# Attention units in pairs: one turn for two units, with two sets of probabilities

## The chip, the cores and the metric

One NeuronCore of one Trainium2 chip runs the whole program in one launch. The metric is device time in microseconds, as the median of repeated runs. TensorE does matrix products and transpositions, ScalarE and VectorE work on tiles in SBUF and PSUM, GpSimd does element work on SBUF and issues the indirect transfers, and SyncE issues the other transfers.

## The reference

The input is x of 16 x 512 x 256. Everything is computed in float32.

```
xn  = layernorm(x)
q, k, v = xn Wq[h], xn Wk[h], xn Wv[h]          # 16 heads of 64
wei = softmax(causal(q k^T / 8))                 # 512 x 512 per batch and head
att = concat_h(wei v) Wo + bo
ffn = xn + mlp(xn, shared) + sum over the top 2 of 16 experts of value * mlp(xn, expert)
out = x + att + ffn                              # mlp(x) = (silu(x wg) * (x wu)) wd
```

## The kernel before

`stage_a` normalises x, makes the router's logits and splits the attention weights into high and low parts. Every product in float32 is made as three products of rounded parts (`PASSES`: high by high, low by high, high by low), so each intermediate result leaves PSUM twice: ScalarE writes its rounded high part, then VectorE subtracts that from the bank and writes the low part.

`stream` is the main part. A unit is one pair of heads of one batch: 128 units, eight to a batch. A step u of `STEPS` works on several units at once, in an order written out by hand for each engine:

- TensorE (loop at L844): the transpositions of unit u's normalised probabilities (L722, three fills called 3, 1 and 20 after the query blocks that they hold, two halves r each), the scores of unit u+1 (L733, the same three fills, a bank for each head), tick 0, the projections k (L695), v (L708) and q (L695) of unit u+2, the output projection of unit u-2 (L763, in every fourth group with the shared expert's down product L768), once a batch the shared expert's gate and up (L779), once a batch the transposition of the next batch's xn (L790), tick 1, and last the product of probabilities and values of unit u, `weigh` (L747).
- A tick works on three tiles of 256 routed rows, each at another stage: down product `dn` (L808), gate and up `gu` (L821), transposition `xt` (L831). There are 79 tiles and two ticks a step in steps 49 to 89.
- VectorE: `split_out` of the unit before (L1039), its three copies of transposed probabilities (L1010), eight maxima of the scores (L1017; the mask is added and the result is written to SBUF with the row's extreme as bias), `invert` (L1023), then the low parts (L1028, L1200, L1206), the v copy, the addition of the output projection (L1053), and from step 91 on the addition of gathered expert rows (`add_routed`, L1221). In steps 0 to 12 `route` stands in this queue too: it ranks the tokens by expert.
- ScalarE: `split_out`, three copies of transposed probabilities, eight exponentials (L890), and the high parts (L896, L945, L950), the expert's tanh (L941) and output `y` (L934).
- GpSimd: `normalise`, probabilities by the inverse of their sum (L1346), eight a unit, then the base rows, and the indirect transfers.

PSUM has eight banks, `d_bank`. `order(u)` lists the blocks of a step; the banks are dealt out in turn, and `take` makes TensorE wait until the block that held the bank eight places before has been read. SyncE's transfers are paced by the semaphores of finished TensorE blocks (`pace`).

One set of probabilities, `probs` of [128, 4, 2, 512], holds a unit. `probs_t`, `bias`, `total` and `inverse` are single, `ks`, `qs`, `v` and `out_t` double, `y` single.

## Time and profile before

| | |
|---|---|
| median of 3 runs | 1910.63 us (1910.23 to 1911.14) |
| profiled execution: its time | 1912.04 us |
| its span, first to last instruction | 1910.2 us |
| mean granted TensorE clock | 0.989 |
| TensorE busy | 1861.8 us, 97% |
| VectorE, ScalarE, GpSimd busy | 1393.5, 1228.0, 1006.9 us |
| time in the last chain on TensorE | 90% |

The page gives for each engine the time in which it was busy. TensorE's matmuls overlap each other, so a busy TensorE can still lose time between two matmuls: that is read from the distance of their starts. The timeline merges equal instructions in a row, and prints the start of the first and how many there are. Where a window cuts into a run of them, only those that end inside or behind its start are listed, which gives the start of a single one. A block's length is the distance from its start to the start of the next.

### The profile page before, as it was taken

What the parts mean: (1) busy time and instruction counts of PE and PEld (TensorE: products, weight loads), DVE (VectorE), ACT (ScalarE), POOL (GpSimd) and SP (SyncE); (2) the same over time, 40 slices, a digit from 0 to 9 for tenths busy, and PEclk for the clock granted to TensorE, in tenths of its full rate; (3) what the DMA queues carried; (4) which work ended last, traced back from release to release, by engine and by line L of the source; (5) the groups of instructions that cost most, each with busy time, mean ns of one, the idle gap of its engine ahead of it and who ended that gap; (6) DMA issues with size and microseconds to landing.
All of it is one profiled execution on the core that took longest, in us unless ns stands there. A gap on an engine that the chain in (4) does not pass through costs nothing.

```text
span 1910.2 us, 53274 instructions
## 1 busy us (share of the span) xinstructions
PE 1861.8 (97%) x20422; PEld 1690.2 (88%) x20422; DVE 1393.5 (73%) x4092; ACT 1228.0 (64%) x3354; POOL 1006.9 (53%) x1506
## 2 busy tenths in 40 slices
PE   5889999999999999999999999999999999999998
PEld 2479899999999998999999999999999999898987
DVE  7678877777777766667666676677667888788875
ACT  4556566766666665666666666666666666666664
POOL 0243447686777643343344343443435868676772
PEclk9889999999999999999999999999999999999999
DMA  9545322434343304545445445445422242323220
GB/s 269 205 145 188 128 76 98 150 114 150 116 135 114 126 27 149 173 148 171 163 167 172 145 161 191 147 145 194 152 82 79 90 121 87 117 68 117 71 66 17
DMA packets 158602, 249.91 MB, mean 131 GB/s; under 512 B 27280, under 2 KB 112528, under 8 KB 158352
## 3 DMA queue, kind: packets, MB, share of 16 engines
q1 hardware_dynamic: 134688, 150.79, 24.2%
q0 software_dynamic: 23664, 95.70, 15.4%
q8 instruction: 166, 2.72, 0.6%
q14 instruction: 84, 0.69, 0.1%
HBM read 151.54 MB, written 94.90 MB: 129 GB/s over the span
## 4 chain that ended last, share of the span: by engine, by line
PE 90%; DVE 2%; POOL 2%; issue 1%; ACT 0%; DMA 0%; POOLq 0%; DVEq 0%; SPq 0%
PE d_bank L695 19%; PE d_bank L747 15%; PE d_bank L733 13%; PE d_bank L722 11%; PE d_bank L763 9%; PE d_bank L708 9%; PE d_bank L821 6%; PE d_bank L808 3%; PE d_bank L779 2%; POOL d_probs L1346 1%; PE d_bank L831 1%; PE d_bank L768 1%; DVE d_probs L1017 1%; PE d_bank L790 0%; DVE d_probs_t L1010 0%
## 5 line engine op out<-in xcount | busy, mean ns | idle before, releaser
L1346 POOL TENSOR_SCALAR d_probs<-d_probs,d_inverse 128x512 f32<-128x512 f32 (+3 forms) x1024 | 556.8, 558 | 714.9 <-DVE d_inverse L1023 714.6
L890 ACT ACTIVATE d_probs<-d_probs,d_bias 128x512 f32<-128x512 f32 (+3 forms) x1024 | 562.6, 552 | 156.5 <-DVE d_bias L1017 156.5
L1017 DVE CUSTOM_DVE_ANT_0 d_probs<-d_bank,mask 128x512 f32<-128x512 f32 (+3 forms) x1024 | 430.2, 484 | 2.8 <-PE d_bank L733 2.2
L695 PE MATMUL d_bank<-d_xnt,wqk_all 128*128 128x512 f32 x1536 | 410.0, 402 | 0.6 <-PEq L146 0.6
L695 PEld LDWEIGHTS d_bank<-d_xnt,wqk_all 128*128 128x128 f32 x1536 | 272.3, 189 | 52.4 <-issue 0.7
L747 PE MATMUL d_bank<-d_probs_t,d_v 128*64 128x128 f32 x5120 | 307.8, 275 | 0.0
L747 PEld LDWEIGHTS d_bank<-d_probs_t,d_v 128*64 128x64 f32 x5120 | 276.9, 137 | 17.0 <-issue 5.2
L733 PE MATMUL d_bank<-d_ks,d_qs 64*128 64x512 f32 (+3 forms) x3072 | 277.6, 327 | 6.3 <-issue 4.8
L733 PEld LDWEIGHTS d_bank<-d_ks,d_qs 64*128 64x128 f32 x3072 | 246.6, 189 | 22.0 <-issue 5.5
L722 PEld LDWEIGHTS d_bank<-ident_r,d_probs_moved 64*128 64x128 f32 x5120 | 223.4, 136 | 33.4 <-issue 33.1
L722 PE MATMUL d_bank<-ident_r,d_probs_moved 64*128 64x64 f32 x5120 | 239.0, 245 | 9.8 <-POOL d_probs L1346 9.2
L1028 DVE TENSOR_TENSOR d_qs<-d_bank,d_qs 128x512 fp32r<-128x512 f32 x128 | 88.5, 691 | 199.8 <-ACT d_qs L896 199.8
L908 ACT ACTIVATE d_out_t<-d_bank 128x512 fp32r<-128x512 f32 x128 | 76.5, 597 | 241.0 <-PE d_bank L747 241.0
L883 ACT ACTIVATE d_probs_t<-d_bank 128x512 f32<-128x512 f32 (+1 forms) x384 | 188.3, 525 | 50.6 <-PE d_bank L722 36.9
L763 PEld LDWEIGHTS d_bank<-wo_all,d_out_t 128*128 128x128 f32 x1536 | 200.9, 190 | 12.2 <-issue 1.7
L1010 DVE COPY d_probs_t<-d_bank 128x512 f32<-128x512 f32 (+1 forms) x384 | 206.2, 591 | 5.6 <-PE d_bank L722 5.6
L763 PE MATMUL d_bank<-wo_all,d_out_t 128*128 128x256 f32 x1536 | 206.5, 281 | 1.5 <-DVE d_out_t L1039 1.5
L708 PEld LDWEIGHTS d_bank<-wv_all,d_xnt 128*128 128x128 f32 x1536 | 197.7, 189 | 10.8
L708 PE MATMUL d_bank<-wv_all,d_xnt 128*128 128x256 f32 x1536 | 199.7, 280 | 0.0
L890 ACT ACTIVATION_READ_ACCUMULATOR d_probs<-d_probs,d_bias 128x1 f32 x1024 | 193.5, 189 | 0.0
L1039 DVE TENSOR_TENSOR d_out_t<-d_bank,d_out_t 128x512 fp32r<-128x512 f32 x128 | 88.2, 689 | 105.6 <-ACT d_out_t L908 104.9
L1337 POOL DMA_INDIRECT d_rows<-routed_rows,slot x128 | 131.9, 1031 | 34.3 <-issue 34.2
(126 smaller groups left out, 2207.3 us busy)
## 6 DMA issues: line engine op xcount, KB each, us to landing
queued_rows<-d_zeros SPq DMA_DIRECT2D x79, 256.0 KB, 2.4
d_x<-queued_rows SPq DMA_DIRECT2D x79, 256.0 KB, 3.8
routed_rows<-d_y SPq DMA_DIRECT2D x79, 256.0 KB, 2.4
expert_rows<-d_w SPq DMA_DIRECT2D x32, 384.0 KB, 3.0
a_x_in<-in_L_attn_x SPq DMA_DIRECT2D x16, 512.0 KB, 8.0
xn_rows<-a_xn SPq DMA_DIRECT2D x16, 512.0 KB, 4.9
d_normal<-xn_rows SPq DMA_DIRECT2D x32, 256.0 KB
d_base<-in_L_attn_x SPq DMA_DIRECT2D x32, 256.0 KB, 3.1
```

What stands on the lines that cost most here:

```text
L695: last = pe.matmul(to[:, :], wqk[:, n % PAIRS, "qk".index(kind), wa, k, :], xnt[n // PAIRS % 2][:, xb, k, :], start=first, stop=(k == KD - ...
L708: last = pe.matmul(to[:, t * 2 * P:(t + 1) * 2 * P], xnt[b % 2][:, xa, k, tok * P:(tok + 1) * P], wv[:, wb, k, cols], start=(k == 0 and (x ...
L722: last = pe.transpose(to[r][:, off:off + DK].bitcast(F32R), moved[half(r), i, h, j * P:(j + 1) * P], ident[half(r), half(r)])
L733: last = pe.matmul(to[h][:, at * P:at * P + cols], qs[r][qa][half(h), i * P:(i + 1) * P], ks[r][kb][half(h), 0:cols], start=(n == 0), stop ...
L747: last = pe.matmul(to[half(h), i * P:(i + 1) * P], v[u // 2 % 2][:, j, col:col + DK], probs_t[fill][:, h, at + j, :], start=(j == 0), stop ...
L763: last = pe.matmul(to[:, s * D:(s + 1) * D], out_t[g % 2][oa][:, j, cols], wo[:, wb, g % 4 * GROUP + j, :], start=(j == 0 and n == 0), sto ...
L883: act.activation(probs_t[fill][:, :, :, half(0)], bank(f"t{fill}", u)[:, 0:2 * slots * DK].rearrange("p (h j n) -> p h j n", h=2, n=DK), A ...
L890: act.activation(part, part, ACT.Exp, bias=bias[:, i, h:h + 1], scale=-1.0, accum_out=total[which][:, at % 4:at % 4 + 1]).then_inc(exp_don ...
L1010: dve.tensor_copy(probs_t[fill][:, :, :, half(1)], bank(f"t{fill}", u, 1)[:, 0:2 * slots * DK].rearrange("p (h j n) -> p h j n", h=2, n=DK ...
L1017: dve.tensor_tensor_reduce(out=probs[:, i, h, 0:cols], in0=bank(f"s{fill}", u, h)[:, at * P:at * P + cols], in1=mask[:, T - cols:T], scale ...
L1337: pool.indirect_dma_start(out=rows[m % 4 // 2][:, m % 2 * 2 + n, :], out_offset=None, in_=dram["routed"][:, :], in_offset=bass.IndirectOff ...
L1346: pool.tensor_scalar(part, part, inverse[which][:, at % 4:at % 4 + 1], 1.0, ALU.mult, ALU.mult).then_inc(norm_done, 1)
```

## The change

The steps are taken in pairs, called turns: a = 2 x turn and b = a + 1. Each engine's loop is written out anew for a turn.

- TensorE: transpositions of a and of b, scores of the next pair (a+2, b+2), tick (a,0), k of unit a+4, v, output projection, tick (a,1), q of a+4, k of b+4, gate, tick (b,0), v, q of b+4, output projection, up, and so on, tick (b,1), `weigh` of a and of b. v belongs now to the pair in work, so its projection and use fall in the same turn, and one buffer holds it.
- Probabilities, `probs_t`, `bias`, `total` and `inverse` exist twice, for a and b. The probabilities are laid out without the gaps of the causal triangle (`PART_AT`, 2560 columns instead of 4096).
- `out_t` is single, `y` double, and `hid` lies in the low half of `hs`. In `stage_a` the staged weights lie elsewhere.
- One of the twelve copies of transposed probabilities in a turn moves from VectorE to ScalarE (`take_probs(20, b, 1)`).
- ScalarE puts a's eight exponentials, tick (a,0)'s y and tanh, b's four exponentials of (3,h) and (1,h), then the high parts of xt, k and hidden rows. VectorE does the maxima of both units in a row; `add_routed` of all items of the turn before stands behind `invert(31, b+2)`.
- GpSimd's normalisations, the ticks' weight gathers, the scatters and row gathers are ordered by turns too. SyncE's pace waits for other blocks. The routing's vector work is spread differently over the steps.

The core of the diff:

```diff
-        def order(u):
-            rows_part = ["t20", "t20", "s3", "s3", "s1", "s1"]
-            kinds = ["t3", "t3", "t1", "t1", *rows_part, "s20", "s20", 0, "k", "v", "gate", "q",
-                     "o", "up", "sum0", "sum1", "rank0", "rank1", "n0", "n1", 1, "w"]
+        def order(turn):
+            a, b = turn * 2, turn * 2 + 1
+            kinds = [("t3", a), ("t1", a), ("t20", a), ("t3", b), ("t1", b), ("t20", b),
+                     ("s3", a), ("s1", a), ("s20", a), ("s3", b), ("s1", b), ("s20", b),
+                     (0, a), ("k", a), ("v", a), ("o", a), (1, a), ("q", a), ("k", b), ("gate", b), (0, b), ("v", b),
+                     ("q", b), ("o", b), ("up", b), ("sum", b), ("rank", b), ("n", b), (1, b), ("w", a), ("w", b)]
...
+                for turn_of in TURNS:                      # TensorE
+                    a, b = turn_of * 2, turn_of * 2 + 1
+                    attends = 0 <= a < UNITS
                     if attends:
-                        transposes(3, u)
-                        transposes(1, u)
+                        for u in (a, b):
+                            transposes(3, u)
+                            transposes(1, u)
+                            transposes(20, u)
+                    if there("s3", a):
+                        for u in (a, b):
+                            scores(3, u)
+                            scores(1, u)
+                            scores(20, u)
+                    ticks(a, 0)
+                    if there("k", a):
+                        project("k", a)
+                    if there("v", a):
+                        project_v(a)
+                    if there("o", a):
+                        project_out(a)
+                    ticks(a, 1)
+                    if there("k", a):
+                        project("q", a)
+                        project("k", b)
+                    if there("gate", b):
+                        expand("gate", b)
+                    ticks(b, 0)
+                    if there("v", b):
+                        project_v(b)
+                    if there("k", b):
+                        project("q", b)
+                    if there("o", b):
+                        project_out(b)
...
+                    ticks(b, 1)
                     if attends:
-                        transposes(20, u)
...
+                        weigh(a)
+                        weigh(b)
...
+                    if attends:                            # ScalarE
+                        for u in (a, b):
+                            take_probs(3, u)
+                            take_probs(1, u)
+                            take_probs(20, u)
+                        take_probs(20, b, 1)
+                    if ahead:
+                        for i in (3, 1, 2, 0):
+                            exponential(i, 0, a + 2)
+                            exponential(i, 1, a + 2)
+                    n = tick(a, 0)
+                    if "dn" in n:
+                        take_y(n["dn"])
+                    if "gu" in n:
+                        slot_gate(n["gu"])
+                    if ahead:
+                        for i in (3, 1):
+                            exponential(i, 0, b + 2)
+                            exponential(i, 1, b + 2)
+                    if "xt" in n:
+                        split_xt(n["xt"])
+                    if there("k", a):
+                        split_projected("k", a)
+                    if "gu" in n:
+                        split_slots(n["gu"])
+                    if ahead:
+                        for i in (2, 0):
+                            exponential(i, 0, b + 2)
+                            exponential(i, 1, b + 2)
+                    if there("v", a):
+                        take_v(a)
...
+                    if ahead:                              # VectorE
+                        for i in (3, 1, 2, 0):
+                            maximum(i, 0, a)
+                            maximum(i, 1, a)
+                        maximum(3, 0, b)
+                        maximum(3, 1, b)
+                        invert(31, a + 2)
+                        for i in (1, 2, 0):
+                            maximum(i, 0, b)
+                            maximum(i, 1, b)
+                        invert(20, a + 2)
+                    route(a, 0)
+                    n = tick(a, 0)
+                    gated(n)
+                    if there("k", a):
+                        split_projected("k", a)
+                    if "gu" in n:
+                        split_slots(n["gu"])
+                    if ahead:
+                        invert(31, b + 2)
+                    for part in range(2):
+                        for m, item in enumerate(ITEMS):
+                            if item[0] // 2 == turn_of - 1:
+                                add_routed(m, part)
+                    if there("o", a):
+                        add_out(a)
...
+                    if there("v", b):
+                        take_v(b)
```

## Rows read from the trace of the kernel before

**Rows 1.** The page, part 1: busy time, share of the span, instructions of each engine.

```profile
PE 1861.8 (97%) x20422; PEld 1690.2 (88%) x20422; DVE 1393.5 (73%) x4092; ACT 1228.0 (64%) x3354; POOL 1006.9 (53%) x1506
```

**Rows 2.** Waits of TensorE over the span: total us, times, longest.

```profile
PE d_bank L722 <- POOL d_probs L1346: 9.2, 8, 2.8
```

**Rows 3.** Timeline of TensorE, one steady unit: start, busy us, instruction, count.

```profile
590.07 1.55 PE L763 MATMUL d_bank<-wo_all,d_out_t 128*128 128x256 f32 x12
591.54 2.40 PE L747 MATMUL d_bank<-d_probs_t,d_v 128*64 128x128 f32 x40
593.88 1.84 PE L722 MATMUL d_bank<-ident_r,d_probs_moved 64*128 64x64 f32 x40
595.55 2.12 PE L733 MATMUL d_bank<-d_ks,d_qs 64*128 64x512 f32 x24
597.60 1.65 PE L695 MATMUL d_bank<-d_xnt,wqk_all 128*128 128x512 f32 x6
599.09 1.55 PE L708 MATMUL d_bank<-wv_all,d_xnt 128*128 128x256 f32 x12
...
603.32 2.41 PE L747 MATMUL d_bank<-d_probs_t,d_v 128*64 128x128 f32 x40
```

**Rows 4.** The same timeline in narrow windows at the borders of blocks.

```profile
591.23 0.39 PE L763 MATMUL d_bank<-wo_all,d_out_t 128*128 128x256 f32 x2
...
591.71 2.25 PE L747 MATMUL d_bank<-d_probs_t,d_v 128*64 128x128 f32 x38
...
593.67 0.28 PE L747 MATMUL d_bank<-d_probs_t,d_v 128*64 128x128 f32 x2
...
595.88 1.79 PE L733 MATMUL d_bank<-d_ks,d_qs 64*128 64x512 f32 x22
...
597.40 0.27 PE L733 MATMUL d_bank<-d_ks,d_qs 64*128 64x128 f32 x2
...
597.94 1.31 PE L695 MATMUL d_bank<-d_xnt,wqk_all 128*128 128x512 f32 x5
```

**Rows 5.** Timeline at a first maximum that finds VectorE free.

```profile
209.85 1.67 PE L733 MATMUL d_bank<-d_ks,d_qs 64*128 64x512 f32 x15
...
210.88 0.69 DVE L1017 CUSTOM_DVE_ANT_0 d_probs<-d_bank,mask 128x512 f32<-128x512 f32 x1
```

**Rows 6.** The page's group of exponentials, and VectorE and ScalarE in a tile step's timeline.

```profile
L890 ACT ACTIVATE d_probs<-d_probs,d_bias 128x512 f32<-128x512 f32 (+3 forms) x1024 | 562.6, 552 | 156.5 <-DVE d_bias L1017 156.5
...
1001.13 0.68 DVE L1017 CUSTOM_DVE_ANT_0 d_probs<-d_bank,mask 128x512 f32<-128x512 f32 x1
...
1001.85 0.72 ACT L890 ACTIVATE d_probs<-d_probs,d_bias 128x512 f32<-128x512 f32 x1 [1.13 <-DVE d_bias L1017]
...
1003.99 0.29 DVE L1017 CUSTOM_DVE_ANT_0 d_probs<-d_bank,mask 128x128 f32<-128x128 f32 x1
...
1004.27 0.57 ACT L934 ACTIVATE d_y<-d_bank 128x512 f32<-128x512 f32 x1
...
1006.82 0.69 DVE L1028 TENSOR_TENSOR d_ks<-d_bank,d_ks 128x512 fp32r<-128x512 f32 x1 [0.20 <-ACT d_ks L896]
...
1007.42 0.53 DVE L1206 TENSOR_TENSOR d_slot_hs<-d_slot_hid,d_slot_hs 128x256 fp32r<-128x256 f32 x1
```

**Rows 7.** TensorE in the same timeline: down, gate and up, behind the tick k.

```profile
1001.97 0.98 PE L808 MATMUL d_bank<-d_w,d_slot_hs 128*128 128x256 f32 x6
...
1002.79 1.60 PE L821 MATMUL d_bank<-d_xt,d_w 128*128 128x256 f32 x12
...
1004.52 1.63 PE L695 MATMUL d_bank<-d_xnt,wqk_all 128*128 128x512 f32 x6
```

**Rows 8.** Timelines of VectorE and TensorE in late steps.

```profile
1503.57 2.46 DVE L1221 SCALAR_TENSOR_TENSOR d_acc<-d_rows,weight,d_acc 128x256 f32<-128x256 f32 x4
...
1505.96 0.68 DVE L1039 TENSOR_TENSOR d_out_t<-d_bank,d_out_t 128x512 fp32r<-128x512 f32 x1
...
1516.86 2.09 PE L722 MATMUL d_bank<-ident_r,d_probs_moved 64*128 64x64 f32 x40
```

More of the change, by code:

```diff
@@ L55 @@
 FIRST_SCATTER = 12
+PART_AT = {}
+for part_of in ((3, 0), (3, 1), (1, 0), (1, 1), (2, 0), (2, 1), (0, 0), (0, 1)):
+    PART_AT[part_of] = sum((i + 1) * P for i, _ in PART_AT)
+PROBS = 2 * sum(i + 1 for i in range(QT)) * P
 def gate_cols(k):
@@ L434, in stream @@
         y_ready, y_done = sem("y_ready"), sem("y_done")
[L435 removed]
+        y_stored = [sem(f"y_stored{r}") for r in range(2)]
         gathered = [sem(f"gathered{r}") for r in range(4)]
@@ L515, in stream @@
         banks, held, taken = {}, [None] * 8, 0
-        for u in STEPS:
-            for kind, r, t in order(u):
+        for turn_of in TURNS:
+            for kind, r, t in order(turn_of):
                 at = taken % 8
@@ L688, in project @@
                 def project(kind, u):
-                    to, n = take(kind, u), u + 2
+                    to, n = take(kind, u), u + 4
                     if n >= PAIRS:
@@ L1283, in _ @@
                         split_slots(n["gu"])
-                    for part in range(2):
-                        for m in done:
-                            add_routed(m, part)
-                    route(u, 1)
+                    if ahead:
+                        invert(20, b + 2)
+                    if there("k", a):
+                        split_projected("k", b)
+                    if there("gate", b):
+                        gate(b)
+                    route(b, 0)
+                    n = tick(b, 0)
@@ L1289, in _ @@
+                    if b in PACK_AT:
+                        split_pack(PACK_AT[b])
+                    if there("n0", b):
+                        split_normal(b)
+                    n = tick(b, 1)
+                    gated(n)
+                    if there("up", b):
+                        split_hidden(b)
+                    if "gu" in n:
+                        split_slots(n["gu"])
+                    route(b, 1)
+                    if attends:
+                        split_out(a)
             @block.gpsimd
@@ L1362, in _, with gather_ahead @@
                                    pattern=[[1, P]], channel_multiplier=-1).then_inc(made, 2)
-                for u in STEPS:
-                    b, k = (u + 2) // PAIRS, (u + 2) % PAIRS
-                    if there("s3", u):
+                def gather_ahead(u, part):
+                    n = TICKS.get((u, part))
+                    if n is not None and 1 <= n and n + 1 < SLOT_TILES:
+                        gather_weights(n + 1)
+                for turn_of in TURNS:
+                    a, b = turn_of * 2, turn_of * 2 + 1
+                    ahead = there("s3", a)
+                    if ahead:
+                        for i in (3, 1, 2, 0):
+                            for h in range(2):
+                                normalise(i, h, a + 2)
+                    gather_ahead(a, 0)
+                    if ahead:
@@ L1377, in _ @@
-                    if there("s20", u):
+                                normalise(i, h, b + 2)
+                    gather_ahead(a, 1)
+                    if ahead:
                         for i in (2, 0):
                             for h in range(2):
-                                normalise(i, h, u + 1)
-                    n = TICKS.get((u, 1))
-                    if n is not None and 1 <= n and n + 1 < SLOT_TILES:
-                        gather_weights(n + 1)
-                    if u in SCATTER_AT:
-                        for half_of in range(2):
-                            scatter(*SCATTER_AT[u], half_of)
@@ L1387, in _ @@
-                    for m, item in enumerate(ITEMS):
-                        if item[0] == u:
-                            gather_rows(m)
+                                normalise(i, h, b + 2)
+                    for u in (a, b):
+                        batch, k = (u + 2) // PAIRS, (u + 2) % PAIRS
+                        if 0 <= batch < B and k < QT:
+                            prepare(batch, k)
+                        if u == FIRST_TICK - 1:
+                            for t in range(2):
+                                gather_weights(t)
@@ L1416, in program @@
         keep["probs_at"] = nc.sbuf_base
-        keep["probs"] = sb("d_probs", [P, QT, 2, T])
+        keep["probs"] = [sb(f"d_probs{r}", [P, PROBS]) for r in range(2)]
         keep["wo_in"] = nc.alloc_sbuf_tensor_at("wo_in", [P, PAIRS, D], F32, offset=keep["probs_at"])
```

382 lines of the change are left out of this document (183 added, 199 removed).

## The prediction

> **What bounds the kernel now.** I read the page's busy line first: TensorE is busy 1861.8 us of the 1910.2 us span, 97% [rows 1]. Next the list of waits: the largest one behind the start-up, transpositions waiting for GpSimd's normalised probabilities, is 9.2 us in all [rows 2]. So the change has almost no idle TensorE time to win. What it can win lies inside the busy time, and that is seen only in the order of starts on TensorE. One unit of attention in the steady middle [rows 3] goes: transpositions at 593.88, scores at 595.55, then k, v, q and the output projection from 597.60 to 603.32 (5.72 us). The values products take 2.34 us (591.54 to 593.88). So t = 1.67, s = 2.05, four projections 5.72, w = 2.34: 11.78 us a unit. In a step with expert tiles each of the two ticks adds 2.55 us (1001.97 to 1004.52) [rows 7].
>
> **What the change removes: three borders between kinds of matmul, once per two units.** Starts inside the blocks [rows 4], each against the regular pitch of its own block:
> - projection to values: ten intervals from 590.07 to 591.23 are 0.12 each; two matmuls are left there and the next kind starts at 591.54, so the last is followed after 0.20 instead of 0.12 (+0.08); the first pair of w takes 0.17 (591.54 to 591.71) against 0.11 (18 pairs to 593.67) (+0.06);
> - values to transpositions: 593.67 to 593.88, 0.21 against 0.11 (+0.10);
> - transpositions to scores: the first pair of s takes 0.33 (595.55 to 595.88), where a 512 wide matmul's regular pitch is 0.23 (last point) (+0.10);
> - scores to projection: 597.40 to 597.60, 0.20 against 0.11 (+0.09), and the first k matmul 0.34 (597.60 to 597.94) against 0.23 (five intervals to 599.09 [rows 3]) (+0.11).
>
> Sum 0.54 us per unit. Two units as one save one such set per turn: 64 x 0.54 = 34.6 us. The upper end is 36. The lower end is 24: if the scores of b after those of a, or the values products, pay their slow first pair again.
> By the Trainium skill (TensorEngine Tiling (Array Packing), Key Properties) it is a change of tiling mode that drains TensorE. Between transpositions and scores the mode stays 64x128 and a first pair of 0.33 still shows; by the rule that 0.10 has another cause and may recur inside the pair of score blocks, and the saving would be 64 x 0.44 = 28 us, 6 us less. I keep the row.
>
> **What it adds 1: the first block behind the scores waits for a bank.** The eight banks go round by the written order. Now 24 banks (12 for t, 12 for s) are taken in a row, so the block behind the scores takes the bank of s20 of unit a, free only when VectorE has done all maxima of a but one. Before, that block took one of the transpositions' banks, long empty. Time from the turn's first transposition (T): t of a and b end at 3.33. The first maximum starts 1.03 behind the start of s (209.85 to 210.88) [rows 5], at 4.37. The (0,0) maximum starts 2.86 later (1001.13 to 1003.99) [rows 6] and is out after 0.29 and the accumulator's read, 7.55. TensorE wants the bank at 3.33 + 1.95 + 1.85 + 0.10 = 7.24. So it starts at 7.57: +0.33 in each of 63 turns, 20.8 us. Bounds 0.1 to 0.45 a turn (6 to 28 us), since it is a difference of two chains of 3 us.
>
> **2: tile ticks stand in ScalarE's queue behind both units' exponentials.** Steps 49 to 89, some 20 turns. ScalarE works its queue in order. Its exponential starts 0.72 behind the maximum (1001.13 to 1001.85), T 5.09. The four of (3,h) and (1,h) of a take 2.42 (1001.85 to 1004.27); all eight of a unit 562.6 / 128 = 4.40, so the other four 1.98 [rows 6]: 9.49. The old tile's y (0.57 long, the next starts 0.1 before its end): 9.96. The tile's tanh needs gate/up: TensorE dn 0.82 from 7.57 to 8.39, ready 1.60 + 0.04 later [rows 7]: 10.03, done 10.29. Then four exponentials of b, 2.42: 12.71. Only then the high halves of xt, of k and of the tile's hidden rows, each some 0.5 behind the other and ready at 13.3, 13.8 and 14.1. VectorE follows with 0.60 for xt (from 13.33), 0.60 for k (1006.82 to 1007.42; from 13.93) and 0.53 for the hidden rows (14.54 to 15.07) [rows 6]. The next tick's down product needs those. TensorE gets there at 7.57 + 2.55 + 4.29 (k, v, o, three quarters of 5.72) = 14.41 and waits until 15.12: +0.71. Before, it had four projections between the two ticks and one unit's exponentials ahead. The third tick: from 15.12 tick 2.44, q and k 2.86: wanted at 20.42; q of a, ready at 19.2, goes through ScalarE and VectorE ahead of the hidden rows, out at 21.0: +0.6. The fourth and the next turn's first are in time. A turn with shared-expert gate has 1.4 us more ahead of the third tick, a turn with the added down product 0.7 more ahead of the second; each drops its wait. So 15 turns x 0.71 + 15 x 0.6 = 19.7 us. Bounds: 0 if the chain is 0.7 shorter than I read, 30 if 0.35 longer. Weight gathers keep ahead (GpSimd issues the earliest at T 13, needed at 22).
>
> **3: VectorE's queue in the late turns.** From step 91 four gathered-row additions a step go ahead of split_out: 0.60 each (1503.57 to 1505.96 for four) [rows 8]. Now eight a turn stand behind k of a and ahead of q, k of b and take_v of b. Ladder: k of a, held by ScalarE's exponentials, 12.5 to 13.1; inversion 13.3; eight additions 18.1; add_out, q of a, inversion, k of b 20.0; the v copy 20.7. v is now computed and used in the same turn, and weigh(a) wants it at 7.57 + two times 5.72 - 0.17 = 18.84. Wait 1.9 us in a plain turn, 1.3 with the batch's turn, 0.5 with the added down product, none with the gate: 4 x 1.9 + 3 x 1.3 + 4 x 0.5 = 13.5 us. What went late there before: the first score block waited for split_out's bank behind the additions (transposition block busy 2.09 instead of 1.84 us, [rows 3, 8]), 0.1 to 0.45 a step, about 7 us in all, and that goes. Net +6.5, bounds -7 and +20.
>
> **Rest.** y's second buffer, the joined hid and the compact probabilities take nothing off the path. The twentieth transposition copy moved to ScalarE ends at T 4.63, ahead of the first exponential at 5.09: nothing, 0.5 a turn were it later. SyncE's paces move by up to a few us; each tile row load is still issued over 5 us before its use: nothing. v, out_t in one buffer: their readers are TensorE blocks of earlier order, nothing. Start, routing steps and end: the 9.2 us of [rows 2] are waits for probabilities of single units; longer lead removes part of them, while the routing's vector work now sits in the same queue as in point 3. I take -3, bounds -12 and +11.
>
> **Sum** against the profiled execution (1912.04 us; its span 1910.2): -34.6 + 20.8 + 19.7 + 6.5 - 3 = +9.4. The median of the runs, 1910.63, lies 1.4 below that execution, so the forecast is 1910.6 + 9.4 = 1920.0 us.
>
> **Rivals.**
> - The new waits stay small and the borders pay. For it: DVE 73% and ACT 64% busy have room [rows 1], and each new wait is a difference of 0.3 to 0.7 us between long chains. -34.6, banks +12, ticks +5, late turns -1, rest 0: -18 or 1892. It decides when the (0,0) maximum is out by T 7.4 and the hidden rows by T 14.6. Chance 0.30.
> - Halfway, one of the three waits missing: 1906 to 1914, most likely 1910. Chance 0.15.
> - Slower still: VectorE's queue is the bound of every turn with extra vector work, from routing (turns 0 to 5) and additions (16 turns), at 1.9 us each without the relief that I gave to gate and down turns: 22 x 1.9 = 42 in place of the 3.5 of points 3 and rest: 1958 at the worst, 1938 with half of it. It decides where take_v ends behind T 19 + extra work. Chance 0.12. By the Trainium skill (TensorEngine Tiling (Array Packing), PSUM Bottleneck) a TensorE made faster by tiling leaves the copies out of PSUM as the limit; the 73% of DVE speaks against it as a mean, the order of the queue for it.
> - The change doesn't do what it says: the borders between a and b cost as before (each of the second blocks pays 0.2 again): only 10 us saved, 1945. Against it: k, v and o have neither slow last nor slow first matmuls. Chance 0.03.
> - The forecast, own range 1914 to 1932: 0.40.
>
> **How the numbers follow.** Predicted is the likeliest case, 1920.0. The range 1891 to 1938 takes in the first two rivals and half of the third; about 2 in 10 is left out, as the first rival's lower half (down to 1880) and the worst of the third lie outside. About 0.2% (4 us) is what can be told from no change. Faster: 0.30 + 0.03 = 0.33. Within: 0.11, from the halfway case and the forecast's low edge. Slower: 0.56.
>
> **What would show it.** Border pitches: one 0.20 exit and one slow first pair per turn instead of two; were there more, the first term fails. The block behind the scores starting at T 7.24 instead of 7.57 refutes point 1. In tile turns, down products of the second and third tick with waits of 0.7 and 0.6 us behind VectorE's hidden rows; turns of 34.8 us where two steps took 33.7. In late turns, weigh waiting 1.9 us for VectorE's v copy. If turns of the middle region are 23.4 us (23.56 before) point 1 is right; at 23.0 it was too high.

## The result and the profile after

| | before | after |
|---|---|---|
| median of the runs | 1911.24 us (8 runs, 1909.40 to 1914.82) | 1938.38 us (7 runs, 1930.20 to 1941.23) |
| ratio, with its 95% interval | | 1.0131 [1.0113, 1.0149] |
| profiled execution: its time, its span | 1912.04, 1910.2 us | 1939.24, 1937.5 us |
| mean granted TensorE clock | 0.989 | 0.977 |

The change makes the kernel 27.1 us slower. The forecast was 9.4 us slower (1920.0, range 1891 to 1938). The sign holds, and the terms for the tile turns and the late turns came out near their size; the saving on borders and the wait behind the scores were both priced too high. What is missing is a cost that the sum didn't contain at all: TensorE's clock.

The head of the page of the kernel after: span, the busy line (against [rows 1]), the slices of granted clock in tenths, and the shares of the last chain.

```profile
span 1937.5 us, 53312 instructions
...
PE 1867.3 (96%) x20422; PEld 1701.9 (88%) x20422; DVE 1360.9 (70%) x4028; ACT 1263.4 (65%) x3418; POOL 994.2 (51%) x1506
...
PEclk9989999999999999999999999999999999999999
...
PE 73%; ACT 10%; DVE 10%; DMA 1%; issue 1%; POOL 0%; SPq 0%; DVEq 0%; POOLq 0%
```

TensorE is busy 5.5 us longer for the same 20422 matmuls, where 34.6 us of borders were to go. ScalarE and VectorE have come into the last chain with 10% each (0% and 2% before). The tenths of granted clock hardly show anything: each digit is the mean of 48 us.

TensorE's waits in the kernel after (total us, times, longest); [rows 2] was the largest behind the start-up before.

```profile
PE d_bank L780 <- DVE d_v L1108: 16.5, 12, 4.9
PE d_bank L841 <- DVE d_slot_hs L1280: 14.6, 30, 0.6
PE d_bank L854 <- DMA d_w<-expert_rows,weight_row: 2.6, 1, 2.6
```

The wait for GpSimd's probabilities is gone, and the two behind VectorE that the prediction named stand in its place: values products behind VectorE's v copy, and down products behind VectorE's hidden rows, 30 times, which is the predicted 15 + 15.

A steady middle turn on TensorE, the kernel after; it answers to the unit of [rows 3]. Below the "..." are narrow windows at the block behind the scores.

```profile
580.72 3.50 PE L753 MATMUL d_bank<-ident_r,d_probs_moved 64*128 64x64 f32 x80
584.05 4.18 PE L764 MATMUL d_bank<-d_ks,d_qs 64*128 64x512 f32 x48
588.27 1.65 PE L726 MATMUL d_bank<-d_xnt,wqk_all 128*128 128x512 f32 x6
589.76 1.55 PE L739 MATMUL d_bank<-wv_all,d_xnt 128*128 128x256 f32 x12
591.15 1.52 PE L796 MATMUL d_bank<-wo_all,d_out_t 128*128 128x256 f32 x12
592.51 2.91 PE L726 MATMUL d_bank<-d_xnt,wqk_all 128*128 128x512 f32 x12
...
599.49 4.59 PE L780 MATMUL d_bank<-d_probs_t,d_v 128*64 128x128 f32 x80
604.01 0.42 PE L753 MATMUL d_bank<-ident_r,d_probs_moved 64*128 64x64 f32 x6
...
587.93 0.28 DVE L1091 CUSTOM_DVE_ANT_0 d_probs<-d_bank,mask 128x128 f32<-128x128 f32 x1
...
588.27 0.30 PEld L726 LDWEIGHTS d_bank<-d_xnt,wqk_all 128*128 128x128 f32 x2 [0.19 <-DVE d_bias L1091]
```

This is a plain turn, one without expert tiles, shared expert or next batch. It is 604.01 - 580.72 = 23.29 us long, where two steps took 23.56. The 80 transpositions stand in one row of 3.33 us. Another middle turn, 50 us later:

```profile
630.26 3.50 PE L753 MATMUL d_bank<-ident_r,d_probs_moved 64*128 64x64 f32 x80
633.59 5.60 PE L764 MATMUL d_bank<-d_ks,d_qs 64*128 64x512 f32 x48
639.12 1.66 PE L726 MATMUL d_bank<-d_xnt,wqk_all 128*128 128x512 f32 x6
```

Here the same 48 score matmuls take 5.53 us instead of 4.22, with no wait. The stretches of the kernel after (length, busy us and instructions of PE, PEld, DVE, ACT, POOL; granted clock; DMA share; GB/s) say why: the first line is the score block of the plain turn, the second the transpositions of the slow turn, the third its scores.

```profile
584.00:588.00 4.00, 4.00 (x54) 3.71 (x52) 3.56 (x15) 3.43 (x10) 0.11 (x1) 1.00 0.23 72
630.20:633.60 3.40, 3.40 (x86) 3.34 (x82) 2.60 (x5) 2.87 (x6) 2.49 (x4) 1.00 0.25 86
633.70:637.00 3.30, 3.30 (x26) 3.02 (x24) 2.18 (x9) 2.08 (x5) 2.69 (x3) 0.50 0.34 119
```

TensorE is busy all the time in all three. Behind 80 transpositions in a row the granted clock falls to 0.50, which is 1.2 GHz instead of 2.4 GHz. A stretch at half clock is called a spell here. This one costs 5.53 - 4.22 = 1.31 us.

Over the whole span, the kernel after has 18 spells between 210 us and the last two turns. Sixteen of them begin within 0.5 us of the end of a row of 80 transpositions, with no wait of TensorE in that row. The other two begin just after TensorE has stood still, for expert weights and for the v copy. The kernel before has one spell in that region, a double one at 721 us, and that one too follows a wait, inside a row of 40. The instructions in front of which TensorE stood still, first two of the kernel after and then one of the kernel before, each with its wait in brackets:

```profile
728.82 2.57 PE L854 MATMUL d_bank<-d_xt,d_w 128*128 128x256 f32 x12 [2.58 <-DMA d_w<-expert_rows,weight_row]
1684.56 6.25 PE L780 MATMUL d_bank<-d_probs_t,d_v 128*64 128x128 f32 x80 [3.16 <-DVE d_v L1108]
...
719.66 0.83 PE L722 MATMUL d_bank<-ident_r,d_probs_moved 64*128 64x64 f32 x16 [1.87 <-POOL d_probs L1346]
```

And a stretch just behind the second and behind the third, of the kernel after and of the kernel before:

```profile
1685.00:1688.20 3.20, 3.20 (x35) 3.20 (x32) 1.81 (x4) 0.00 (x0) 2.44 (x4) 0.50 0.13 41
...
721.20:727.90 6.70, 5.71 (x32) 4.98 (x29) 4.27 (x19) 3.11 (x10) 2.75 (x5) 0.50 0.37 123
```

**Where the 27.3 us of span went.** Starts of the same unit's transpositions in both traces (unit 16 k is turn 8 k), from the TensorE timelines. "Clean" takes off 1.3 us for each spell, and gives back an estimated 2.6 us for the one of before:

| units | before | after | difference grows by | spells after | clean | by the prediction's terms |
|---|---|---|---|---|---|---|
| start to 16 | 308.11 | 308.02 | -0.1 | | | |
| 16 to 48, middle | 704.85 | 703.65 | -1.1 | 2 | -3.7 | -3.4 |
| 48 to 88, tiles | 1399.94 | 1423.90 | +25.2 | 8 | +17.4 | +15.5 |
| 88 to 124, late | 1859.41 | 1894.59 | +11.2 | 8 | +0.8 | +2.7 |
| to the end, with the start | 1910.2 | 1937.5 | -8.0 | | -8.0 | -5.1 |

The last column spreads -0.21 a turn (-34.6 + 20.8, by 64) over all turns and puts the other terms where they belong. Clean, the sum is +6.5, against the forecast's +9.4. The spells make up the rest, some 21 us; 16 x 1.31 = 21.0 is also what the sixteen behind rows of transpositions come to, since the two behind waits stand against the double one of before. That every spell costs 1.3 us is an estimate: the one at 1684.9 lies in values products, where 80 take 6.19 us (1684.56 to 1690.75) instead of 4.52.

A tile turn of the kernel after, second tick (the turn starts at 1280.85):

```profile
1293.84 1.58 PE L796 MATMUL d_bank<-wo_all,d_out_t 128*128 128x256 f32 x12
...
1295.37 0.42 DVE L1280 TENSOR_TENSOR d_slot_hs<-d_slot_hid,d_slot_hs 128x256 fp32r<-128x256 f32 x1
...
1295.93 0.95 PE L841 MATMUL d_bank<-d_w,d_slot_hs 128*128 128x256 f32 x6 [0.51 <-DVE d_slot_hs L1280]
```

And a late turn, started at 1558.73, where VectorE's additions stand ahead of q's low part and the v copy:

```profile
1575.54 2.47 DVE L1295 SCALAR_TENSOR_TENSOR d_acc<-d_rows,weight,d_acc 128x256 f32<-128x256 f32 x6 [1.67 <-DMA d_acc<-partial_rows]
...
1578.52 0.68 DVE L1102 TENSOR_TENSOR d_qs<-d_bank,d_qs 128x512 fp32r<-128x512 f32 x1
...
1579.78 0.68 DVE L1108 COPY d_v<-d_bank 128x512 f32<-128x512 f32 x1
```

### The profile page after: what moved, and what is told of

It reads as the page before. It is cut to its first block, busy times and chain, and to the rows that moved or that the text cites. A ratio compares the mean times of both kernels' runs of the same rounds, so it can differ in the third digit from the quotient of the medians.

```text
span 1937.5 us, 53312 instructions
## 1 busy us (share of the span) xinstructions
PE 1867.3 (96%) x20422; PEld 1701.9 (88%) x20422; DVE 1360.9 (70%) x4028; ACT 1263.4 (65%) x3418; POOL 994.2 (51%) x1506
## 3 DMA queue, kind: packets, MB, share of 16 engines
q0 software_dynamic: 23664, 95.70, 15.5%
## 4 chain that ended last, share of the span: by engine, by line
PE 73%; ACT 10%; DVE 10%; DMA 1%; issue 1%; POOL 0%; SPq 0%; DVEq 0%; POOLq 0%
PE d_bank L780 15%; PE d_bank L726 13%; PE d_bank L753 11%; ACT d_probs L935 8%; PE d_bank L764 8%; PE d_bank L739 6%; PE d_bank L796 6%; PE d_bank L854 5%; DVE d_probs L1091 3%; PE d_bank L841 3%; PE d_bank L812 2%; DVE d_acc L1295 2%; PE d_bank L801 1%; DVE d_qs L1102 1%; PE d_bank L864 1%
## 5 line engine op out<-in xcount | busy, mean ns | idle before, releaser
L1444 POOL TENSOR_SCALAR d_probs<-d_probs,d_inverse 128x512 f32<-128x512 f32 (+3 forms) x1024 | 544.9, 548 | 656.6 <-DVE d_inverse L1097 653.2
L726 PE MATMUL d_bank<-d_xnt,wqk_all 128*128 128x512 f32 x1536 | 392.4, 398 | 2.0 <-PEq L150 0.6
L780 PE MATMUL d_bank<-d_probs_t,d_v 128*64 128x128 f32 x5120 | 297.4, 276 | 16.6 <-DVE d_v L1108 16.5
L764 PE MATMUL d_bank<-d_ks,d_qs 64*128 64x512 f32 (+3 forms) x3072 | 293.6, 347 | 0.1
L764 PEld LDWEIGHTS d_bank<-d_ks,d_qs 64*128 64x128 f32 x3072 | 262.7, 205 | 22.4 <-DVE d_bias L1091 0.5
L928 ACT ACTIVATE d_probs_t<-d_bank 128x512 f32<-128x512 f32 (+1 forms) x448 | 219.4, 535 | 32.7 <-PE d_bank L753 12.9
L753 PE MATMUL d_bank<-ident_r,d_probs_moved 64*128 64x64 f32 x5120 | 225.5, 245 | 1.7 <-DVE d_qs L1102 1.7
L796 PEld LDWEIGHTS d_bank<-wo_all,d_out_t 128*128 128x128 f32 x1536 | 194.6, 189 | 6.8 <-issue 1.7
L1084 DVE COPY d_probs_t<-d_bank 128x512 f32<-128x512 f32 (+1 forms) x320 | 162.4, 573 | 0.0
L941 ACT ACTIVATE d_qs<-d_bank 128x512 fp32r<-128x512 f32 x128 | 75.8, 592 | 132.6 <-PE d_bank L726 132.6
```

What stands on the lines that cost most here:

```text
L726: last = pe.matmul(to[:, :], wqk[:, n % PAIRS, "qk".index(kind), wa, k, :], xnt[n // PAIRS % 2][:, xb, k, :], start=first, stop=(k == KD - ...
L753: last = pe.transpose(to[r][:, off:off + DK].bitcast(F32R), moved[u % 2][half(r), at_p:at_p + P], ident[half(r), half(r)])
L764: last = pe.matmul(to[h][:, at * P:at * P + cols], qs[r][qa][half(h), i * P:(i + 1) * P], ks[r][kb][half(h), 0:cols], start=(n == 0), stop ...
L780: last = pe.matmul(to[half(h), i * P:(i + 1) * P], v[:, j, col:col + DK], probs_t[u % 2][fill][:, h, at + j, :], start=(j == 0), stop=(j = ...
L796: last = pe.matmul(to[:, s * D:(s + 1) * D], out_t[oa][:, j, cols], wo[:, wb, g % 4 * GROUP + j, :], start=(j == 0 and n == 0), stop=(j == ...
L928: act.activation(probs_t[u % 2][fill][:, :, :, half(r)], bank(f"t{fill}", u, r)[:, 0:2 * slots * DK].rearrange("p (h j n) -> p h j n", h=2 ...
```

## The experiments

The theory: the missing time is the clock, which falls behind 80 transpositions in a row; the new waits have the size that their rows show, and can be removed one by one. The rival: the new waits, or the pace of the other engines behind them, bring the clock down or the time up by themselves, and the length of the row has no part in it. For two of the 18 spells, those behind waits, the rival has the trace on its side; the experiments are about the other sixteen.

### A score block inside the row of transpositions: e2_scores_between

The kernel after, with a's first score block moved between b's transposition blocks, so that 64 and 16 stand in a row instead of 80. One border more is paid.

```diff
-            kinds = [("t3", a), ("t1", a), ("t20", a), ("t3", b), ("t1", b), ("t20", b),
-                     ("s3", a), ("s1", a), ("s20", a), ("s3", b), ("s1", b), ("s20", b),
+            kinds = [("t3", a), ("t1", a), ("t20", a), ("t3", b), ("t1", b), ("s3", a), ("t20", b),
+                     ("s1", a), ("s20", a), ("s3", b), ("s1", b), ("s20", b),
```

> The changed kernel, with the scores of fill 3 of unit a put between the transpositions 1 and 20 of unit b: 64 transpositions in a row instead of 80. Theory of the run of transpositions: 0 to 5 half-clock spells instead of 17, -15 to -22 us; the first maximum also starts 0.56 us earlier, so the block behind the scores finds its bank free, -0.33 us in 63 turns, against about +0.2 us a turn for two more borders: about 1905 to 1912 us. Rival (spells from TensorE's waits): 12 to 17 spells remain, 1925 to 1930 us.

Measured: 1915.66 us (1911.51 to 1918.22) with 1914.82 for the kernel before beside it, ratio 1.0004 [0.9994, 1.0013]. TensorE's timeline and, from the list of waits, its two new waits:

```profile
597.50 2.83 PE L753 MATMUL d_bank<-ident_r,d_probs_moved 64*128 64x64 f32 x64
600.16 0.95 PE L764 MATMUL d_bank<-d_ks,d_qs 64*128 64x512 f32 x6
600.96 0.76 PE L753 MATMUL d_bank<-ident_r,d_probs_moved 64*128 64x64 f32 x16
```

```profile
PE d_bank L780 <- DVE d_v L1114: 23.0, 14, 4.7
PE d_bank L841 <- DVE d_slot_hs L1286: 18.5, 30, 0.8
```

One spell is left of 18, at 1558 us, behind a wait of 1.81 us for the v copy; behind rows of transpositions there is none. Although a border is added, the plain turn is shorter by 0.21 (23.29 before this edit, here 23.09, unrounded 23.293 and 23.087), since the first scores begin at 2.66 (600.16 - 597.50) instead of 3.33, and the bank behind the scores is free sooner by as much. The profiled execution is 24.3 us shorter (1939.24 to 1914.99). Worked out: 17 spells x 1.31 = 22.3, 64 x 0.21 = 13.4, and against them the two waits, which grow by 10.4 (16.5 to 23.0, 14.6 to 18.5): 25.3. So what the time lacks to the theory's 1905 to 1912 is about what the two waits have grown by, and not a matter of the clock. The whole 1.3% of the change is undone by one block's place.

### The order of the maxima: e3_maxima_order

The kernel after, with the (0,0) maximum ahead of (2,1), and exponentials and normalisations likewise, so that the bank that the block behind the scores takes is read sooner. The row of 80 stays.

```diff
-        NTH = {(3, 0): 0, (3, 1): 1, (1, 0): 2, (1, 1): 3, (2, 0): 4, (2, 1): 5, (0, 0): 6, (0, 1): 7}
+        NTH = {(3, 0): 0, (3, 1): 1, (1, 0): 2, (1, 1): 3, (2, 0): 4, (0, 0): 5, (2, 1): 6, (0, 1): 7}
```

> The changed kernel, with the maxima, exponentials and normalisations in the order (3,0) (3,1) (1,0) (1,1) (2,0) (0,0) (2,1) (0,1): the bank that the block behind the scores takes is free 0.48 us earlier. Theory (point 1 of the prediction, TensorE waits 0.33 us there in every turn): plain middle turns fall from 23.29 to about 22.97 us, in all -15 to -21 us, 1917 to 1923 us; the half-clock spells stay about 17. Rival (no such wait; the borders saved less instead): plain turns stay at 23.29, 1938 us.

Measured: 1933.67 us (1933.06 to 1941.86), ratio to before 1.0115 [1.0089, 1.0141], which overlaps with that of the change. The plain turn is mostly 23.19 instead of 23.29. The sixteen middle turns together take 391.2 us without spells (395.09 less three), against 393.0 (395.63 less two), 0.12 a turn. So the wait of point 1 exists, but is worth some 0.11 us a turn and not 0.33. 15 spells stay: 12 at the end of a row of 80, and three behind waits of 2.1 to 2.8 us.

### The old kernel with 80 in a row: e5_before_twice

The kernel before, with each block's transpositions made twice into the same bank. It has none of the change, but 80 transpositions stand in a row in each step.

```diff
+                    for i, at in PARTS[fill]:
+                        for h in range(2):
+                            for j in range(i + 1):
+                                for r in range(2):
+                                    off = (h * slots + at + j) * DK
+                                    last = pe.transpose(to[r][:, off:off + DK].bitcast(F32R),
+                                                        moved[half(r), i, h, j * P:(j + 1) * P], ident[half(r), half(r)])
                     last.then_inc(t_ready, 1)
```

> The kernel before, with every transposition of the probabilities made twice in a row (two passes over the same bank): 80 in a row in each of 128 steps, with none of the changed kernel's waits. The added work is 128 x 1.67 = 214 us. Theory of the run of transpositions: half-clock spells in some 30 of the 128 runs (17 of 62 in the changed kernel), each at the end of a run, so 2125 + 40 = about 2165 us. Rival (spells from waits): no more spells than before in the steady part (1 between 200 and 1890 us), 2125 us.

Measured: 2135.31 us, one run. Its timeline of TensorE at the end of a row (the second pass is L729), and the stretches of the row and of what follows:

```profile
1016.41 0.83 PE L729 MATMUL d_bank<-ident_r,d_probs_moved 64*128 64x64 f32 x16
1017.08 3.66 PE L740 MATMUL d_bank<-d_ks,d_qs 64*128 64x512 f32 x24
1020.67 0.98 PE L815 MATMUL d_bank<-d_w,d_slot_hs 128*128 128x256 f32 x6
```

```profile
1010.00:1017.00 7.00, 7.00 (x134) 6.76 (x133) 4.14 (x8) 3.48 (x7) 1.38 (x2) 1.00 0.56 196
...
1017.00:1020.30 3.30, 3.30 (x28) 3.02 (x28) 2.35 (x8) 1.52 (x4) 0.00 (x0) 0.54 0.27 84
```

The row of 80 alone brings the spells: 24 score matmuls take 3.59 us instead of 2.05 [rows 3], at a granted clock of 0.54. None of the new waits is in this trace. But there are only 19 spells behind more than 100 such rows (17 without any wait of TensorE, two with one of 0.6 and 1.6 us just before), and none from 250 to 800 us, where the plain steps are 13.45 us long (11.78 + 1.67). So a row of 80 makes a spell possible, and something else decides which rows get one. The time lies between the two expectations: 128 x 1.67 = 214 for the transpositions, some 25 for the spells, and 220.5 measured against the kernel before beside it (1914.82). So some 18 us came back: 5 of them are the wait for GpSimd's probabilities (9.2 before, 4.0 here), the rest was not traced.

### Products in place of transpositions: e1b_plain_products and e10_before_plain

Both kernels, with each transposition written as a plain product with the same identity; the probabilities are written in rounded form for that. In the first 80 stand in a row, in the second 40.

```diff
-                                    last = pe.transpose(to[r][:, off:off + DK].bitcast(F32R),
-                                                        moved[u % 2][half(r), at_p:at_p + P], ident[half(r), half(r)])
+                                    last = pe.matmul(to[r][:, off:off + DK], moved[u % 2][half(r), at_p:at_p + P],
+                                                     ident[half(r), half(r)], start=True, stop=True)
```

> The changed kernel with each transposition of the probabilities made as a plain matrix product with the identity (GpSimd writes the normalised probabilities rounded for it, so they are coarser than the reference's). Theory: it is the transpositions that do not hold up the clock; with plain products of the same size no half-clock spells between 250 and 1880 us (17 in the changed kernel), about 1918 us. Rival (small products as such, or the new waits): 10 to 20 spells stay, 1935 to 1940 us.

> The kernel before with each transposition made as a plain product (GpSimd writes the probabilities rounded for it, coarser than the reference's): 40 in a row, 0.11 us a pair instead of 0.083, so some 2.2 us in a row and 128 x 0.55 = 70 us of added work. If only a long run of small products lets the clock fall: no more than 3 half-clock spells between 200 and 1900 us, about 1985 us. If small plain products let it fall at any length: dozens of spells, 2020 us or more.

Measured: 2093.19 us for the changed kernel with products, 1974.21 us for the one before, one run each. The first lies far above both of its expectations. First the changed kernel's timeline and stretches, then the other's timeline:

```profile
664.04 5.59 PE L753 MATMUL d_bank<-ident_r,d_probs_moved 64*128 64x64 f32 x80
669.44 6.27 PE L764 MATMUL d_bank<-d_ks,d_qs 64*128 64x512 f32 x48
```

```profile
664.00:668.40 4.40, 4.40 (x74) 4.37 (x72) 3.32 (x6) 3.02 (x6) 3.48 (x4) 0.90 0.37 123
669.00:672.30 3.30, 3.30 (x24) 3.02 (x26) 1.19 (x3) 1.55 (x3) 1.89 (x2) 0.50 0.34 119
```

```profile
563.31 2.42 PE L722 MATMUL d_bank<-ident_r,d_probs_moved 64*128 64x64 f32 x40
565.57 2.11 PE L733 MATMUL d_bank<-d_ks,d_qs 64*128 64x512 f32 x24
```

The theory for the first of these, that transpositions as such don't hold up the clock and plain products would, falls. 56 of its 64 rows have a spell, and in 36 of them the clock falls before the row ends. Plain products of this size are slower as well (40 take 565.57 - 563.31 = 2.26 us at full clock, 0.113 a pair; as transpositions 1.67 us, 0.083 a pair, [rows 3]), so the row is longer (80 take 4.49 at full clock), and with the longer row come more spells. The slower products are 64 x (4.49 - 3.34) = 74 us of the 155 us that this kernel takes above the changed one; how the rest divides was not traced. The row of 40 products, 2.26 us, has two spells in the steady part, both with a wait of 1.6 and 1.4 us inside the row, so none that the row alone brings. That kernel is 60 us slower than the one before, where 128 x 0.59 = 76 would be expected; that difference too was not traced.

### ScalarE and VectorE serve the tile first: e6_tiles_first

e2_scores_between, and in the first two ticks of a turn ScalarE writes the high parts of xt and of the hidden rows ahead of b's exponentials and of k and q, and VectorE follows. ScalarE's lines of the first tick:

```diff
+                    if "xt" in n:
+                        split_xt(n["xt"])
+                    if "gu" in n:
+                        split_slots(n["gu"])
                     if ahead:
                         for i in (3, 1):
                             exponential(i, 0, b + 2)
                             exponential(i, 1, b + 2)
-                    if "xt" in n:
-                        split_xt(n["xt"])
                     if there("k", a):
                         split_projected("k", a)
-                    if "gu" in n:
-                        split_slots(n["gu"])
```

> The kernel with scores between the transpositions (1915.7 us), and in ticks (a,0) and (a,1) ScalarE and VectorE take the tile's xt and hidden rows ahead of b's exponentials and of k and q. Theory (point 2 of the prediction: the down products wait behind VectorE's hidden rows, 0.7 and 0.6 us, 18.5 us of such waits in the list): they go, 1895 to 1900 us. Rival (ScalarE's total queue is what binds, the wait moves to k, q or the probabilities): less than 5 us, 1911 to 1916 us.

Measured: 1892.28 us (1890.37 to 1894.16), ratio to before 0.9892 [0.9875, 0.9908]. The down products' wait goes from 18.5 to 2.6 us:

```profile
PE d_bank L780 <- DVE d_v L1114: 23.0, 14, 4.7
...
PE d_bank L841 <- DVE d_slot_hs L1286: 2.6, 10, 0.3
```

The other wait stays at 23.0. The profiled execution is 22.1 us shorter than that of e2_scores_between (1914.99 to 1892.87), 6 more than the wait as listed. The list counts from a modelled end: 0.51 listed was 0.68 from start to start in the tile turn above, and 30 x 0.17 = 5. So point 2 is shown: what was late was the place in two queues, not the engines' speed.

### The v copy ahead of additions: e7_values_first

e2_scores_between, and VectorE does half of the additions of gathered rows, and the routing work of (b,0), behind the v copy.

```diff
-                    for part in range(2):
-                        for m, item in enumerate(ITEMS):
-                            if item[0] // 2 == turn_of - 1:
-                                add_routed(m, part)
+                    done = [m for m, item in enumerate(ITEMS) if item[0] // 2 == turn_of - 1]
+                    for m in done:
+                        add_routed(m, 0)
...
-                    route(b, 0)
                     n = tick(b, 0)
...
                         take_v(b)
+                    route(b, 0)
+                    for m in done:
+                        add_routed(m, 1)
```

> The kernel with scores between the transpositions, and on VectorE the second half of the gathered-row additions and the routing step (b,0) stand behind the copy of v instead of ahead of it. Theory (point 3: the values product waits for the v copy behind VectorE's additions and routing, 23.0 us of such waits): 15 to 20 us go, 1896 to 1901 us; part comes back where q of b and split_out are now later. Rival (VectorE is simply full in those turns, the wait only moves): 1911 to 1916 us.

Measured: 1898.03 us (1894.89 to 1899.45), ratio 0.9921 [0.9904, 0.9938]. The wait for the v copy goes from 23.0 to 1.1 us, the one for the hidden rows stays at 18.5. The profiled execution is 17.5 us shorter; a part of the 21.9 comes back, among it one more spell (two instead of one).

### Both: e8_both

> Both of the last two edits. If points 2 and 3 are separate waits, the gains add: 1876 to 1882 us, 1.8% under the kernel before. If VectorE or ScalarE binds as a whole, 1895 us or more.

Measured: 1873.45 us (1872.13 to 1874.15), ratio 0.9796 [0.9779, 0.9812]. The waits that are left:

```profile
PE d_bank L841 <- DVE d_slot_hs L1286: 2.6, 10, 0.3
...
PE d_bank L780 <- DVE d_v L1114: 1.6, 4, 0.6
```

The two gains add up: in ratios 1.12% and 0.83% below e2_scores_between, 1.95% together, 2.08% measured. There is no spell between 210 us and the last two turns. This version is 2.0% faster than the kernel before, and by the two ratios 3.3% faster than the change. With three groups of instructions in other places the paired turns gain 40 us (1913.53 to 1873.45).

### The same with the row kept: e9_run_kept

e8_both without the edit of e2_scores_between: waits gone, but 80 in a row. Against e8_both:

```diff
-            kinds = [("t3", a), ("t1", a), ("t20", a), ("t3", b), ("t1", b), ("s3", a), ("t20", b),
-                     ("s1", a), ("s20", a), ("s3", b), ("s1", b), ("s20", b),
+            kinds = [("t3", a), ("t1", a), ("t20", a), ("t3", b), ("t1", b), ("t20", b),
+                     ("s3", a), ("s1", a), ("s20", a), ("s3", b), ("s1", b), ("s20", b),
```

> The changed kernel with tiles first and values first, and with the 80 transpositions in a row kept. Against the same with 64 and 16 (1873.5 us): theory of the run: 12 to 20 half-clock spells of 1.3 us each come back between 250 and 1850 us, 1890 to 1900 us. Rival (what the scores between the transpositions gave came from an earlier free bank or fewer waits): no spells, 1875 to 1880 us.

Measured: 1902.42 us (1901.73 to 1904.37), ratio 0.9943 [0.9927, 0.9960]. Ten spells are back, fewer than the 12 to 20 expected, and the time lies above the expected 1890 to 1900. Nine of the ten stand at the end of a row of 80, though the waits behind VectorE are gone; one follows a wait for expert weights. So for the spells at the rows the rival, that the waits bring the clock down, falls from this side as it did from e5_before_twice. Of the 29.0 us to e8_both, 10 x 1.3 = 13 are spells, and 64 x 0.21 = 13.4 the later start of the maxima (23.29 and 23.09 a plain turn). The expectation had left that second part out.

All of them side by side. The row is the longest run of 64 x 64 products without another kind between them. Spells are counted between 210 us and the last two turns; "waited" means that TensorE stood still for 0.6 to 3.4 us just before.

| kernel | row at full clock | spells, row only | spells, waited | half clock in the span |
|---|---|---|---|---|
| before | 1.67 us | 0 | 1 | 42.2 us |
| e10_before_plain | 2.26 us | 0 | 2 | 41.8 us |
| e2_scores_between, e6_tiles_first, e7_values_first, e8_both | 2.67 us | 0, 0, 1, 0 | 1, 1, 1, 0 | 30.9 to 41.3 us |
| after, e3_maxima_order, e9_run_kept | 3.33 us | 16, 12, 9 | 2, 3, 1 | 88.7, 82.0, 71.4 us |
| e5_before_twice | 3.33 us, each step | 17 | 2 | 102.5 us |
| e1b_plain_products | 4.49 us | 56 of 64 rows, startup and waits included | | 307.8 us |

## Why the prediction was right and wrong

**Borders, -34.6: of the right kind, too large.** One set of borders in two goes, but not all of 0.54. In the turn of 580.72 the 80 values products take 4.52 instead of 2 x 2.34 (-0.15), the second k has no slow first matmul (-0.11), the output projection behind v saves 0.12. The two score blocks as one take 4.11, just as two took 2 x 2.05: b's first pair is again slow (0.29 for 0.23), and a later pair waits 0.1 for a bank. So some 0.38 of 0.54 is saved, 24 us, the lower end that the prediction gave. The rule that it weighed there (the Trainium skill, TensorEngine Tiling (Array Packing), Key Properties: a change of tiling mode drains TensorE) would have been nearer with its 28 us: the slow first pair of scores does recur within one mode.

**Point 1, +20.8: the mechanism right, the size a third (63 x 0.11 = 6.9).** The bank is free at 588.27 - 580.72 = 7.55, predicted 7.57. But TensorE wants it at 7.44 and not at 7.24, as the score blocks are slower than the prediction's 1.95 + 1.85. The wait is 0.11, and e3_maxima_order got 0.10 to 0.12 back. Both errors come from the same block and cancel: 23.29 a middle turn, predicted 23.35. That this number fits so well is luck, and the prediction's own sign for it (23.4 right, 23.0 too high) couldn't tell one term from the other.

**Point 2, +19.7: right in place, count and size.** The second tick's down product starts at 1295.93 - 1280.85 = 15.08 (predicted 15.12), where it was wanted at 14.40 (14.41). 30 waits, none in the third tick of the gate's turn and none in the second tick of the turn with the added down product, as said. Clean tile turns are 36.93, 35.59, 35.64 and 34.89 where pairs of steps took 36.43, 34.37, 35.06 and 33.66: 3.5 us a batch, and 4.6 with the 0.27 of the borders put back, 23 us for five batches. The extra 3 us are in no row that was read. e6_tiles_first shows the cause.

**Point 3, +6.5: the net nearly right.** Values products wait for the v copy, 10.5 us in the late turns against 13.5 predicted. What the copy waits behind is as predicted, and also a load of partial sums that comes late (1.67 us ahead of the six additions at 1575.54). Clean, the late part is +0.8, predicted +2.7.

**Rest, -3.** Start, routing and end give -8.0 clean, predicted -5.1 with their share of the borders. In it is one wait of 4.9 us at 203.4, where VectorE's routing scans stand ahead of the v copy; the prediction had named that queue without a price.

**The step that failed** stands in point 1: "t of a and b end at 3.33", and from there on scores by the pitches of the trace before. Each block was priced as so many matmuls at a pitch, as if that held for whatever stands in front. Two rows of 40 transpositions were joined to one of 80, and it was not asked what clock the next block would get; no term and no rival has the clock in it. The kernel before gave little sign of it: its one spell in the steady part, at 721 us, follows a wait of 1.87 us. That term, some 21 us, is three quarters of the result, and by it the forecast missed. The slower rival was no better, though the 1938 of its half price lies next to the measured time. Its mechanism is VectorE's queue as the bound of 22 turns, at 1.9 us each or half of it; the trace has 12 waits for the v copy, 16.5 us in all, and the late turns are only 0.8 us longer when clean.

## What to carry to other kernels

When a change puts more small matmuls or transpositions in a row, look at the granted clock of the block behind them, in stretches of a few microseconds: whole-kernel means (0.989 and 0.977) and busy shares of 97% and 96% hide it. A single block of another size between them can be worth more than the border that it costs: here it took the sixteen spells away. And when two units are joined, list for each engine that works in order what now stands ahead of the one result that TensorE wants next: here two such lists, mended by moving a few calls, were worth 42 us (1915.66 to 1873.45).

## What the runs showed of the hardware

TensorE's granted clock falls from 2.4 to 1.2 GHz while TensorE is busy without a gap (3.40 us busy of 3.40, and then 0.50 granted), behind 80 transpositions of 64 x 64 in a row. Whether it does differs from row to row: 16 of the 58 rows between 210 us and the last two turns of the kernel after, none from 250 to 800 us in e5_before_twice. With 64 in a row it happened once in four kernels (e7_values_first, 1636 us).

Spells were also found just behind waits of TensorE of 0.6 to 3.4 us, two in the kernel after. That the waits cause them was not tested by a run of its own.

The changed kernel's times spread over 11 us and those of e8_both over 2. The mean granted clock of each run fits with more and fewer spells in part: 0.982 in the shortest run of the changed kernel (1930.20) and 0.977 in the profiled one (1939.24), but 0.978 both at 1933.65 and at 1941.23.

By the Trainium skill (TensorE: Matmul & The Clock Gate, Part 4: PE-mode transpose) transpositions don't count as a busy TensorE in the same way as matmuls, so that the full clock doesn't engage for them. The traces agree that it goes behind rows of transpositions, but the rows themselves run at full clock here (granted 1.00 from 630.20 to 633.60). And e1b_plain_products adds that it isn't their mode alone: plain products with the same 64 x 64 shape lose it in 56 of 64 rows, which are also longer.

A transposition of 64 x 64 is quicker than the same product as a matmul: 0.083 us against 0.113 us a pair. What stays open is which property of these small products brings the clock down, since no run changed one alone, and what decides which of the equal rows gets a spell.
